# Order of the first tiles' work in a graph-attention kernel: an earlier load of edge labels, and constants and value rows in another place

**Profile.** The page is one execution under the profiler, slowest core; times in us unless marked ns, Lnnn a source line. Parts: engine busy times, 40 slices in busy tenths (PEclk is TensorE's granted clock), DMA queues, the critical chain, the costliest instruction groups (busy, mean ns, idle before and its releaser), DMA issues.

```text
span 338.6 us, 6449 instructions
## 1 busy us (share of the span) xinstructions
PE 315.9 (93%) x2618; PEld 286.0 (84%) x2618; DVE 249.9 (74%) x408; ACT 139.5 (41%) x251; POOL 77.9 (23%) x74
## 2 busy tenths in 40 slices
PE   7999999729999999999999999999999999999944
PEld 4888758619999999999999999999999999999932
DVE  6885962187786878687869786978797879757781
ACT  4852631224262625252525252525252626262421
POOL 3048000023203420342034204320432043202000
PEclk9999999758999999999999999999999999999995
DMA  7996120420535052505250445052505250301011
GB/s 254 397 397 251 44 82 9 158 88 0 169 125 181 8 193 102 180 9 186 109 184 5 133 164 187 2 188 106 186 2 191 104 185 6 125 2 62 2 62 64
DMA packets 15552, 41.47 MB, mean 122 GB/s; under 512 B 1921, under 2 KB 2209, under 8 KB 15522
## 3 DMA queue, kind: packets, MB, share of 16 engines
q1 hardware_dynamic: 15522, 41.05, 33.9%
HBM read 32.48 MB, written 8.39 MB: 121 GB/s over the span
## 4 chain that ended last, share of the span: by engine, by line
PE 84%; DVE 5%; SPq 4%; DMA 3%; issue 2%; ACT 1%; DVEq 0%
PE lgP L271 40%; PE sP L271 32%; PE trP L338 8%; PE trP L271 3%; SPq L235 2%; DMA xT<-in_xT 2%; DMA adj_sb<-in_adj 1%; PE trP L327 1%; SPq L229 1%; SPq L230 1%; DVE mx L696 1%; DVE area_c L732 1%; DVE keyblk L819 1%; SPq L203 1%; DVE vb L638 0%
## 5 line engine op out<-in xcount | busy, mean ns | idle before, releaser
L271 PE MATMUL lgP<-t_hi,sh 128*128 128x320 f32 x256 | 66.9, 343 | 2.3 <-DVE area_a L683 1.6
L271 PE MATMUL sP<-xh,w_hi 128*128 128x256 f32 x256 | 62.7, 283 | 0.2 <-ACT xh L504 0.2
L271 PE MATMUL sP<-xh,w_lo 128*128 128x256 f32 x256 | 62.6, 283 | 0.0
L271 PE MATMUL lgP<-t_hi,sl 128*128 128x320 f32 x256 | 59.5, 314 | 0.0
L271 PE MATMUL lgP<-t_lo,sh 128*128 128x320 f32 x256 | 59.5, 314 | 0.0
L527 ACT ACTIVATE area_c<-trP 106x512 f32<-106x512 f32 x64 | 36.5, 597 | 49.7 <-PE trP L338 49.7
L519 ACT ACTIVATE sh<-sP 128x512 fp32r<-128x512 f32 x32 | 19.0, 596 | 91.3 <-PE sP L271 85.6
L271 PEld LDWEIGHTS lgP<-t_hi,sh 128*128 128x128 f32 x256 | 41.5, 194 | 12.8 <-issue 6.6
L271 PEld LDWEIGHTS sP<-xh,w_hi 128*128 128x128 f32 x256 | 48.8, 191 | 0.9 <-ACT xh L504 0.7
L271 PEld LDWEIGHTS sP<-xh,w_lo 128*128 128x128 f32 x256 | 48.8, 191 | 0.1
L271 PEld LDWEIGHTS lgP<-t_lo,sh 128*128 128x128 f32 x256 | 44.1, 194 | 0.0
(11 more groups left out here) (126 smaller groups left out, 442.4 us busy)
## 6 DMA issues: line engine op xcount, KB each, us to landing
out<-area_c SPq DMA_DIRECT2D x32, 256.0 KB, 2.4
adj_sb<-in_adj SPq DMA_DIRECT2D x8, 880.0 KB, 6.6
xT<-in_xT SPq DMA_DIRECT2D x11, 512.0 KB, 4.3
xn<-in_xn SPq DMA_DIRECT2D x8, 512.0 KB, 7.4
area_b<-in_xn SPq DMA_DIRECT2D x8, 512.0 KB, 5.0
area_b<-in_xT SPq DMA_DIRECT2D x5, 512.0 KB, 4.7
area_c<-in_wkT SPq DMA_DIRECT2D x8, 256.0 KB, 6.8
area_b<-in_wq SPq DMA_DIRECT2D x8, 256.0 KB, 8.4
```

The lines of the kernel that those rows point to most:

```text
L271: return nc.tensor.matmul(o, a, b, start=start, stop=stop, skip_group_check=True)
```

**Timings so far.**

| what | value |
|---|---|
| time, median of 3 runs | 340.55 us (339.94 to 340.89) |
| profiled execution, its own time | 340.35 us |
| profiled execution, span | 338.6 us |
| PE busy | 315.9 us (93%) |
| DVE busy | 249.9 us (74%) |
| ACT busy | 139.5 us (41%) |
| mean granted TensorE clock | 0.965 |
| PE busy, 65 to 70 and 70 to 75 us | 2.00 and 0.65 us of 5.00 each |

**Task.**

```python
def _gat_attention(self_feat, cond_adj, label_bias, Wq, bq, Wk, bk, Wout, bout):
    kv = self_feat[:, :20]
    qh = (self_feat @ Wq.T + bq).reshape(B, N, H, dh)
    kh = (kv @ Wk.T + bk).reshape(B, 20, H, dh)
    aff = jnp.einsum('bnhd,bmhd->bnhm', qh, kh) * (1.0 / np.sqrt(dh))
    aff = jnp.where(cond_adj[:, :, None, :] > 0, aff, NEG) + label_bias[:, :, None, :]
    w = jax.nn.softmax(aff, axis=-1)
    out_t = jnp.einsum('bnhm,bmf->bnhf', w, kv)
    out = jnp.einsum('bnhf,hgf->bnhg', out_t, Wout) + bout.reshape(H, F // H)
    return out.reshape(B, N, F)

def _forward(v, q, adj, ...):          # v: 2 x 2048 x 512, adj: 2 x 2048 x 2048 x 11
    q_exp = jnp.where((v.sum(-1) == 0)[..., None], 0.0, q[:, None, :])
    self_feat = jnp.concatenate([v, q_exp], axis=-1) @ W_self.T + b_self
    output = self_feat
    for d in range(2):
        A = adj if d == 0 else jnp.swapaxes(adj, 1, 2)
        A = A[:, :, :20, :]
        output = output + _gat_attention(self_feat, A.sum(-1), A @ w_bias + b_bias, ...)
    return v + jax.nn.relu(output)
```

**Change tried.** The second label load and the third load of `xn` are issued ahead of the DMAs into `vt`. `value_rows(1)` and `consts(1, 1)` stand behind the second tile's edges, and `consts(1, 0)` behind the first tile's edges. `turn_edges(0)` and `turn_edges(1)` stand ahead of the last quarter of the logits of tiles 0 and 2. ScalarE and VectorE follow in their orders; on ScalarE, `self_hi(1, 1)` stands ahead of the exponentials of group 0.

```diff
+        valP = [lgP[:, 1, :], trP[:, 0, :]]
...
+            sp.wait_ge(cond_ready, 1)
+            sp.wait_ge(vb_step, L)
+            sp.dma_start(adj_sb[:, :, :, :], adj[1]).then_inc(adj_in, 16)
+            sp.wait_ge(rowsum_ready, 2)
+            sp.dma_start(xn_sb[0], xn[2]).then_inc(xn_in[0], 16)
             sp.wait_ge(crow_ready, 3)
...
-            sp.wait_ge(cond_ready, 1)
-            sp.wait_ge(vb_step, L)
-            sp.dma_start(adj_sb[:, :, :, :], adj[1]).then_inc(adj_in, 16)
-
             for g in range(NSG):
-                if g + 2 < NSG:
+                if 1 <= g and g + 2 < NSG:
...
-            def value_rows():
-
-                for d in range(ND):
-                    pe.wait_ge(wo_in[d], 16)
-                    pe.wait_ge(fold_hi, NFOLD - 3 + d)
-                    pe.wait_ge(fold_lo, NFOLD - 3 + d)
-                    for c in range(KC):
-                        last = mm(foldP[d][0:N20, :], s20T[:, c, :], wo_raw[:, d, c, :], c == 0, c == KC - 1)
-                    last.then_inc(v_done, 1)
+            def value_rows(d):
+
+                pe.wait_ge(wo_in[d], 16)
+                for c in range(KC):
+                    last = mm(valP[d][0:N20, :], s20T[:, c, :], wo_raw[:, d, c, :], c == 0, c == KC - 1)
+                last.then_inc(v_done, 1)
...
-            value_rows()
+            pe.wait_ge(fold_hi, NFOLD - 3)
+            pe.wait_ge(fold_lo, NFOLD - 3)
+            value_rows(0)
...
-            pe.wait_ge(v_ready, ND)
+            pe.wait_ge(v_ready, 1)
 
             for g in range(NSG):
-                logits(2 * g, 0, KC)
+                logits(2 * g, 0, KC - 1)
+                if g == 0:
+                    pe.wait_ge(gc_ready, 2)
+                    turn_edges(0)
+                if g == 1:
+                    pe.wait_ge(gc_ready, 2 * B)
+                    turn_edges(1)
+                logits(2 * g, KC - 1, KC)
+                edges(2 * g)
                 if g == 0:
                     consts(1, 0)
-                    pe.wait_ge(gc_ready, ND)
-                    turn_edges(0)
-                    pe.wait_ge(vbT_ready, 1)
-                    consts(1, 1)
-                edges(2 * g)
+                if g == 1:
+                    pe.wait_ge(v_ready, ND)
...
                 if g == 0:
-                    pe.wait_ge(gc_ready, 2 * B)
-                if g + 1 < NSG:
+                    pe.wait_ge(vbT_ready, 1)
+                    consts(1, 1)
+                    pe.wait_ge(gc_ready, 2 * B - 1)
+                    value_rows(1)
+                elif g + 1 < NSG:
                     turn_edges(g + 1)
...
+            row_sums(0)
             act.wait_ge(k_done, 1)
-            for d in range(ND):
-                act.wait_ge(v_done, d + 1)
-                nc.scalar.activation(rows_a[0:N20, d, :], foldP[d][0:N20, :], ACT.Copy).then_inc(v_ready, 1)
-            row_sums(0)
+            values_out(0)
             consts_hi(0, 0)
             consts_hi(0, 1)
 
             for g in range(NSG):
                 if g == 0:
+                    edges_out(0)
                     consts_hi(1, 0)
-                    edges_out(0)
-                    consts_hi(1, 1)
...
                     self_hi(g + 1, 0)
+                    if g == 0:
+                        self_hi(1, 1)
+                        consts_hi(1, 1)
                     exponentials(g)
                 else:
                     last_exponentials(1)
+                if g == 0:
+                    values_out(1)
+                elif g + 1 < NSG:
+                    self_hi(g + 1, 1)
                 if g + 1 < NSG:
-                    self_hi(g + 1, 1)
                     edges_out(g + 1)
...
-            edge_cap(0)
...
-            for b in range(B):
-                consts_lo(b, 0)
-                consts_lo(b, 1)
+            consts_lo(0, 0)
+            edge_cap(0)
+            consts_lo(0, 1)
...
+                if g == 0:
+                    consts_lo(1, 0)
...
                     self_lo(g + 1, 0)
+                    if g == 0:
+                        consts_lo(1, 1)
                     total(g + 1, 0, 2)
```

More of the change, by code:

```diff
@@ L585, in _, with values_out @@
                                      ACT.Copy).then_inc(fold_hi, 1)
+            def values_out(d):
+                act.wait_ge(v_done, d + 1)
+                nc.scalar.activation(rows_a[0:N20, d, :], valP[d][0:N20, :], ACT.Copy).then_inc(v_ready, 1)
+            row_sums(0)
             act.wait_ge(k_done, 1)
-            for d in range(ND):
-                act.wait_ge(v_done, d + 1)
-                nc.scalar.activation(rows_a[0:N20, d, :], foldP[d][0:N20, :], ACT.Copy).then_inc(v_ready, 1)
-            row_sums(0)
+            values_out(0)
             consts_hi(0, 0)
```

**Outcome.** New time over old: 0.9624, so faster.

The changed kernel took 327.51 us (median of 4 runs, 326.81 to 328.01) beside 340.25 us of the kernel before: a ratio of 0.9624, 95% interval 0.9604 to 0.9645. The profiled execution took 326.81 us, with a span of 325.0 us (338.6 before) and a mean granted clock of 0.986 (0.965 before). It was the fastest of the four runs, so the two profiled executions differ by 13.5 us where the medians differ by 12.7.

The account below looks back on a forecast made before the run. TensorE was taken as the limit except between 59 and 75 us. Standing 7.3 and 1.6, clock 2.3 and 1.4, copied labels 0.7 make 13.3 us; less 0.8 of new waits, 12.5 off 340.55: 328.0 us, range 326.3 to 331.5.

Parts of the forecast that it names:

- The labels' load was the last wait in the kernel before: Before group 1's turned labels: load issued at 63.2 us, landing 4.61 us later; VectorE waited 6.49 us, TensorE stood 7.30.
- The labels would land by 52 us, when VectorE comes to them: Second label load after the change: asked for at about 45.5 us, landing near 52, when VectorE comes to them.
- Constants and value rows are not saved, but fill time that was idle: Batch 1 constants and second value rows (3.2 us of TensorE) fill the time VectorE masks and shifts tiles 0 and 1.
- Standing of 7.3 and 1.6 us and 0.7 us at the copied labels: TensorE idle to be saved: 7.3 us before group 1's turned labels, 1.6 before second tile's logits, 0.7 before second constant.
- Lowered clock, 2.3 us at tile 2 and 1.4 us at tile 1: Saving from the clock no longer falling behind TensorE's stands: 2.3 us and about 1.4 us.
- after each stand the clock fell: Behind TensorE's 1.63 and 7.30 us stands the clock dropped; it averaged 0.75 from 60 to 65 us.
- New waits of 0.8 us: Loss of about 0.8 us: third chunk of tile 2's logits needs VectorE's low part, made after maximum, shift and sum.
- It would be slower if the early loads delayed the value rows' moves: First values wait behind large loads and the clock falls: some 342 us, needing over 13 us new delay; chance slower 0.03.

**Why the prediction was right.**

The forecast was 328.0 us (12.5 us off 340.55), range 326.3 to 331.5; 327.51 was measured, 12.7 us less than the 340.25 of the kernel before that ran beside it (95% interval 12.1 to 13.5).

The main cause of the gain is that TensorE no longer stands still at the first two groups. In the kernel before it stood 9.64 us there (7.30 + 1.63 + 0.71) and ran about 3.6 us longer at a lowered clock; after, it stood 0.16 us, at full clock, and the spans of the two profiled executions differ by 13.6 us (the medians of all runs by 12.7). Two things were needed for it, and each alone gives only part. With the early load of the labels alone the kernel took 335.44 us beside 340.04 (4.6 us off): TensorE still stood 4.14 us. With the new order of constants and value rows, but the load 10.6 us later than in the change (issued at 56.07 in place of 45.44, and still 7.1 us ahead of the 63.19 of the kernel before), it took 334.51 us (5.5 us off, not all of it the order's). With the load and the constants moved but both value rows made first, it took 331.21 us (8.8 us off). All together gives 12.7. What the constants and the earlier turned labels are worth apart from each other, and the `xn` load apart from the labels' load, no run shows. So the gains do not add: one removes VectorE's wait for a DMA, the other fills the 4 to 5 us that VectorE then needs for mask, maximum, shift and low part.

Point by point:

- *The labels' load was the last wait in the kernel before.* Right: moved alone the load gave 4.6 us, and put 10.6 us later in the changed kernel it cost 7.0.
- *The labels would land by 52 us, when VectorE comes to them.* Right: they landed about 50 us, and VectorE took them up at 52.30 us without a wait for the transfer.
- *Constants and value rows are not saved, but fill time that was idle.* Right. With the value rows put back ahead of the constants TensorE stood 3.67 us for the low parts, as long as the value rows take (3.63 us), and the time was 331.21 us. The forecast gave them 3.2 us, from a line that held seven of their eight matmuls; no term of its sum used this.
- *Standing of 7.3 and 1.6 us and 0.7 us at the copied labels.* Right as a sum of time that can be filled: the trace after has none of the three. They were not three separate causes. The 1.63 us and the first fall of the clock lay under the longer wait for the labels: the second mask came at 70.21 us behind the bias, whereas the edges that it reads had ended at 67.0.
- *Lowered clock, 2.3 us at tile 2 and 1.4 us at tile 1.* The sum holds (2.1 and 1.5 us between the two traces), but what the low clock by itself cost in the kernel before was less. With extra matmuls in the long stand, so that the clock stayed at full speed, the kernel took 339.29 us beside 340.54, 1.3 us less, while its logits of tile 2 no longer took 6.11 us. The rest lay over a wait for the low parts (0.34 and 0.58 us at full clock). The step "after each stand the clock fell" was too general: behind 1.63 us it stayed up in three of the four profiled executions that had this stand, and behind 2.93 us in the one that had it.
- *New waits of 0.8 us.* Too large; the trace shows 0.16 us, ahead of the third chunk of tile 2's logits, where they were looked for. VectorE's low part ended at 64.7 us and the first two chunks ended at 64.6. It was 0.6 us too much. The forecast missed by 0.5 us, but that is within the spread of the runs: between the two traces the gain was 13.6 us, not 12.5, and only the median came nearer, at 12.7.
- *It would be slower if the early loads delayed the value rows' moves.* It did not come. The last move's issue ended at 66.25 us, and the first values ran at 72.16 us with no idle time before them.

**What to carry to other kernels.**

A wait for a DMA can be the outer one of several nested waits: work out what ends second before you price the load's move, for that bounds what the move alone can give (here 4.6 of 12.7 us). Then look for work of the limiting engine that has no hurry and put it behind the point where the other engine's chain starts; 5.5 us of constants and value rows (57.0 to 62.6 us) here covered a chain of about the same length. What the work lengthens by at a lowered clock is an upper bound of what the clock costs, for a wait may lie under it (here 2.3 and 1.3 us).

**What the runs showed of the hardware.**

The granted clock did not fall behind each stand. Behind 1.63 us of idle TensorE it fell to 0.50, for some 3 us, in the profiled execution of the kernel before; behind the same stand it stayed at 1.00 in the run with the early load and in both with extra matmuls. Behind 2.93 us (331.21 us run) it stayed at 1.00. Behind 4.14 us (load early alone), 4.90 us (load late) and 7.30 us (kernel before) it was at half, 1.2 of 2.4 GHz, and came back after TensorE had worked again. The window of the kernel before that shows the whole of it, and the one of the run with 8 extra calls:

```profile
75.00:80.00 5.00, 5.00 (x20) 5.00 (x21) 4.04 (x4) 3.42 (x8) 2.60 (x3) 0.55 0.00 0
```

```profile
75.00:80.00 5.00, 4.42 (x30) 4.14 (x31) 4.25 (x5) 3.29 (x8) 2.48 (x3) 1.00 0.00 0
```

The same stretch, the same waits around it, and the clock at 0.55 or 1.00 by what TensorE did before. The Trainium skill, in "TensorE: Matmul & The Clock Gate", Part 1, says that "the default state is throttled, and activity releases the throttle"; these rows agree. It also says that the point at which the throttle lets go varies from run to run. What varies here is the fall: behind the 1.63 us stand it came in one of the four profiled executions that had it. The same page (Terms) puts the penalty at the throttled time times one less the ratio granted; counted from 74.31 us, when TensorE worked again, with the granted clock of the kernel before at 0.50 up to 79 us and at 0.74 in the next, that gives an estimate of 2.6 us (4.69 x 0.50 + 1.00 x 0.26). The run with 8 extra calls got back 1.3 us, so here it is an upper bound.

A matmul of 128x512 f32 from an f32 weight of 128x128 shows as two records, and a call takes 0.86 us (28 records and 12.02 us for 14 calls): each record alone takes about half of that, and a filling sized by one record runs twice as long.
